# Two-layer Perceiver: the low halves of the split keys are subtracted by VectorE instead of GpSimd

**Trace summary.** The page is one execution under the profiler, slowest core; times in us unless marked ns, Lnnn a source line. Parts: engine busy times, 40 slices in busy tenths (PEclk is TensorE's granted clock), DMA queues, the critical chain, the costliest instruction groups (busy, mean ns, idle before and its releaser), DMA issues. The chain is left out here.

```text
span 1710.1 us, 24898 instructions
## 1 busy us (share of the span) xinstructions
PE 1618.4 (95%) x7938; PEld 708.7 (41%) x7938; DVE 1098.0 (64%) x1755; ACT 695.0 (41%) x1305; POOL 1096.2 (64%) x484
## 2 busy tenths in 40 slices
PE   7799999999999999999999999999999999999998
PEld 7433332333323323233233332333656554666554
DVE  4667657675676756766667557668555677654776
ACT  1344445444454444544544445444324420424320
POOL 1189999999999999999999999992101200001300
PEclk9799999999999999999999999999999999999999
DMA  9243222232222232322223222110621100021000
GB/s 290 79 139 77 60 73 73 56 79 72 74 70 61 60 88 58 76 59 65 81 56 76 64 73 72 51 41 15 265 53 24 25 1 13 14 57 22 10 1 25
DMA packets 122346, 113.21 MB, mean 66 GB/s; under 512 B 74954, under 2 KB 104978, under 8 KB 121044
## 3 DMA queue, kind: packets, MB, share of 16 engines
q1 hardware_dynamic: 122292, 112.50, 24.1%
HBM read 44.43 MB, written 2.16 MB: 27 GB/s over the span
## 5 line engine op out<-in xcount | busy, mean ns | idle before, releaser
L446 POOL TENSOR_TENSOR shared<-shared 128x1024 f32<-128x1024 f32 x372 | 920.0, 2473 | 38.4 <-ACT shared L509 11.3
L579 DVE TENSOR_REDUCE maxes<-m_bank 128x1 f32<-128x801 f32 (+1 forms) x512 | 482.5, 984 | 345.9 <-PE m_bank L700 345.7
L509 ACT ACTIVATE shared<-s_bank 128x512 f32<-128x512 f32 (+1 forms) x832 | 470.1, 596 | 528.2 <-PE s_bank L721 515.7
L732 PE MATMUL v_bank<-shared,kv_both 128*64 128x512 f32 (+1 forms) x1664 | 395.6, 603 | 0.0
L718 PE MATMUL s_bank<-q_both,k_both 128*128 128x512 f16 (+1 forms) x832 | 323.0, 388 | 24.7 <-ACT shared L509 24.7
L721 PE MATMUL s_bank<-q_shift,k_one 65*128 65x512 f16 (+1 forms) x832 | 317.6, 382 | 1.6 <-DMA q_shift<-shift_row 1.6
L718 PEld LDWEIGHTS s_bank<-q_both,k_both 128*128 128x128 f16 (+1 forms) x832 | 81.0, 97 | 352.6 <-ACT shared L509 234.7
L1178 POOL TENSOR_TENSOR xs<-xs,xmax 128x512 f32<-128x512 f32 x32 | 33.4, 1042 | 256.6 <-DVE xmax L1397 256.6
L732 PEld LDWEIGHTS v_bank<-shared,kv_both 128*64 128x64 f32 (+1 forms) x1664 | 103.9, 136 | 205.9 <-issue 169.9
L700 PE MATMUL m_bank<-k_one,q_max 64*128 64x512 f16 (+2 forms) x512 | 132.0, 338 | 11.5 <-DVE maxes L579 10.1
L700 PE MATMUL m_bank<-k_both,q_max 64*128 64x512 f16 (+2 forms) x512 | 132.1, 338 | 0.0
(11 more groups left out here) (173 smaller groups left out, 1638.2 us busy)
## 6 DMA issues: line engine op xcount, KB each, us to landing
kv_both<-kv_next SPq DMA_DIRECT2D x32, 416.0 KB, 2.7
k_both<-k_turned SPq DMA_DIRECT2D x32, 400.2 KB, 3.3
raw<-in_ctx SPq DMA_DIRECT2D x32, 384.0 KB
q_both<-q_hi SPq DMA_DIRECT2D x128, 64.0 KB, 2.0
k_one<-k_turned SPq DMA_DIRECT2D x32, 200.1 KB, 3.0
wo<-in_wo SPq DMA_DIRECT2D x2, 2048.0 KB, 10.4
q_max<-q_hi SPq DMA_DIRECT2D x64, 64.0 KB, 1.8
q_shift<-q_lo SPq DMA_DIRECT2D x64, 64.0 KB, 2.0
```

Source lines behind the costliest of these rows:

```text
L446: pool.tensor_tensor(sums[j][0:rows(k), :, :], before[0:rows(k), :, :], probs[k % RING][0:rows(k), :, :], ALU.add).then_inc(sum_added, 1)
L509: act.activation(probs[k % RING][0:n_rows, half, :], s_bank[u % 2][0:n_rows, :], ACT.Exp).then_inc(exp_done, 1)
L579: dve.tensor_reduce(maxes[:, g, part:part + 1], m_bank[r][:, 0:end - first], AX.X, ALU.max).then_inc(max_taken, 1)
L732: last = pe.matmul(v_bank[DC * half:DC * half + DC, :], kv[j][0:rows(t), t, :], probs[t % RING][0:rows(t), half, :], start=(t == 0), stop= ...
```

**Timings so far.**

- median of 3 runs: 1711.16 us (1709.65 to 1714.15)
- the profiled execution: 1711.91 us, its span 1710.1 us
- busy, share of the span: PE 95%, DVE 64%, POOL 64%, ACT 41%
- POOL, 100 to 200 us of the span: busy 96.47 of 100 us
- PE, 100 to 200 us of the span: busy 95.51 of 100 us

**Computes.**

```python
kv_rope = kv_c * cos[None] + _rotate_half(kv_c) * sin[None]
q_r = jnp.einsum('bshq,hqr->bhsr', q_big, W_qr)
k_r = jnp.einsum('bld,hdr->bhlr', kv_rope, W_kr)
scores = jnp.einsum('bhsr,bhlr->bhsl', q_r, k_r)
attn = jax.nn.softmax(scores, axis=-1)
ctx_c = jnp.einsum('bhsl,bld->bhsd', attn, kv_rope)
```

**Patch.** The subtraction `key_lows` moves from GpSimd's list to VectorE's. In the loop it stood between two additions (ahead of addition 3 in even batches, 6 in odd ones). It now stands ahead of maximum step 4 in even batches, where the rope products follow it, and ahead of step 5 in odd batches. For the first two batches it stands after the first rope products, and between two maxima.

```diff
-ROPE_K, KEY_LOW_K = (1, 1), (3, 6)
+ROPE_K = (1, 1)
+KEY_LOW_STEP = (4, 5)
...
-            def key_lows(n, j):
-                pool.wait_ge(key_high, n + 1)
-                pool.tensor_tensor(k_split[:, :, 0, :], kv_next[j][:, :, :], k_split[:, :, 1, :], ALU.subtract).then_inc(key_low, 1)
-
...
-                        if exists(b + 2) and k == KEY_LOW_K[j]:
-                            key_lows(b + 2, j)
...
                 rope(n, n)
-                key_lows(n, n)
...
+            def key_lows(n, j):
+                dve.wait_ge(key_high, n + 1)
+                dve.tensor_tensor(k_split[:, :, 0, :], kv_next[j][:, :, :], k_split[:, :, 1, :], ALU.subtract).then_inc(key_low, 1)
+
...
                         if j == 0 and behind and s == OUT_STEP:
                             add_out(i - 1)
+                        if exists(b + 2) and s == KEY_LOW_STEP[j]:
+                            key_lows(b + 2, j)
                         if exists(b + 3) and s == PRODUCT_STEP[j]:
                             rope_products(b + 3, 1 - j)
                         if exists(b + 1) and s < STEPS_MAX:
...
             rope_products(0, 0)
+            key_lows(0, 0)
             normalise_rows(2)
...
                 query_lows(0, piece)
+                if piece == 1:
+                    key_lows(1, 1)
                 for s in range(4 * piece, 4 * piece + 4):
                     take_max(0, s)
```

**Effect.** Run time went up by 4.0%.

The changed kernel took 1781.53 us (1780.51 to 1781.68, 4 runs) beside 1711.83 us before: 1.0402 times as long, 95% interval 1.0390 to 1.0415, so 69.7 us lost. The profiled execution took 1780.51 us, its span 1778.7 us. The prediction was 1750 us with a range to 1778 us.

The account below looks back on a forecast made before the run. The prediction took TensorE to bound the first attention. A maximum 3.3 us later over 15 pairs gave 50 us, less 9 returned: about +40 us, so 1750 us, range 1719 to 1778.

Parts of the forecast that it names:

- The hold-up between VectorE and GpSimd: Even batch: VectorE waits for GpSimd's running addition, the next addition for VectorE; the subtraction takes over a 2 us wait.
- The order: Even batch: a pending addition (2.39 us) comes between subtraction and rope products, maximum 3.3 us later; otherwise 0.95 us a pair.
- The odd batch: The subtraction fits an idle 1.08 us ahead of a maximum, unless waiting for an addition adds up to 1.5 us a pair.
- the delay of the maximum: Even batch: the maximum comes 3.3 us later and the delay passes to TensorE, 50 us over 15 pairs.
- The 9 us returned: First attention: taking the 1.77 us subtraction off GpSimd returns at most about 9 us, from exponentials' 9.2 us lost to additions.

**Why the prediction was right in its direction and short in its size.**

The main cause: in the even batches the subtraction and the rope products, issued one after the other on VectorE ahead of a maximum that TensorE needs, each wait for a running addition of GpSimd. They take 6.84 us together where the products alone took 3.83 us. TensorE stands 3.25 us for that maximum, and around most of these stands its granted clock falls to half. With the subtraction put back on GpSimd in the even batches alone, 5.6 us of the 69.7 us were left. With four of GpSimd's additions left out there, the two instructions took 1.01 and 1.88 us and the kernel 1708.73 us.

Point by point:

- *The hold-up between VectorE and GpSimd* was right. It was read from one 3.91 us among 1.89 us for the same instruction, and from additions that lasted longer beside it. The Trainium skill, page "SBUF — State Buffer", section "SBUF: two separate sides", states it: a pair of SBUF ports is shared by the two engines as an exclusive lock for a whole instruction, and a VectorE instruction with two SBUF inputs needs it against a GpSimd one that reads SBUF. By that rule the trace agrees: 2.96 us beside additions, 1.01 us without.
- *The order* was right: a waiting addition comes between two VectorE instructions that follow each other. The maximum was forecast 3.3 us later and came 3.0 us later in 13 of the 15 pairs. In the first and the last pair the subtraction was issued as an addition ended; it took 1.02 us and TensorE stood 1.33 us.
- *The odd batch* came out as the likelier case that was forecast: the subtraction took 1.07 us in the gap and cost nothing. The gap ahead of the maximum was given as the reason, but it also needed the subtraction to be issued some 0.2 us before an addition ended. No row of GpSimd was read for that, so this part was luck.
- *The step that failed: the delay of the maximum was taken as TensorE's whole loss, 50 us for 15 pairs.* The sum had no term for what the stand does to TensorE's clock. The 13 pairs with the long stand took 906.5 us before, 946.7 us where matmuls of zeros filled the stands and the clock stayed at 1.00, and 970.2 us in the changed kernel: 40.2 us are the wait and 23.5 us the clock. One fall behind a stand cost 1.64 us: from the end of the stand to the fourth score matmul behind it took 4.78 us (623.59 to 628.37), and 3.14 us for the same instructions behind a filled stand (617.64 to 620.78). A fall within the stand cost 2.3 to 2.6 us. With the stands filled the whole kernel took 1764.85 us in place of 1781.53 us. The Trainium skill, page "TensorE: Matmul & The Clock Gate", Part 1, tells of two levels, 1.2 and 2.4 GHz, the lower one after idleness; the trace agrees, with 0.50 and 1.00 granted around 11 of the 13 stands, while two saw no fall.
- *The 9 us returned* failed too. ScalarE's waits for GpSimd (9.2 us) were counted as time of the kernel. One of them alone was 3.71 us, early on; from 280 us on ScalarE waited 0.38 us about once a pair. With the odd subtractions off GpSimd it still waited 0.38 us, and a pair took 69.78 us as before. In the changed kernel these waits even rose to 38.8 us, as the additions that VectorE had stretched ended later.

So 40.2 us of wait and 23.5 us of clock in the 13 pairs, and 4.9 us in the first and the last, which no run took apart, make the 68.6 us by which the two profiled executions differ. The forecast of 50 less 9 lies near the 40.2 us by luck: too much wait and a return that never came cancel each other. What put the time above the range is the clock: with it given back by the matmuls of zeros, the kernel lay inside the range.

**What to carry to other kernels.**

Before an elementwise instruction with both inputs in SBUF goes from GpSimd to VectorE, count it with what GpSimd runs at that moment: two such instructions in a row, ahead of something that TensorE waits for, can each cost the rest of a GpSimd instruction. How much depends on when they are issued: 2.96 us for the subtraction just after the start of an addition, 1.07 us just before the end of one. Moved work that fits a gap (here the odd batch) may still gain nothing when the relieved engine was on nobody's path. And where a change lets TensorE stand for some microseconds, look at the granted clock in the stand and behind it, and add what it costs.

**What the runs showed of the hardware.**

- One and the same stand of about 3.25 us came out in three ways in one execution: in seven pairs the clock fell within the stand (75.1 to 75.6 us a pair), in four 0.7 to 1.4 us after the matmuls had resumed (74.4 us), in two not at all (72.8 us). A model of the loss that gives each pair the same price is wrong in detail. What decides between the three stays open.
- The fall within the stand came 0.9 to 1.6 us before the matmuls resumed. So those for the maximum took 0.61 us at once, where they took 0.39 us when the fall came later.
- Matmuls of zeros, 14 of about 0.22 us, kept the clock at 1.00 through the 13 pairs (150.84 to 1097.51 us).
- In the start the clock differed between kernels: over 60 to 100 us the mean clock was 0.81 in the changed kernel and 0.70 in the variant with filled stands and in the one with the even subtractions back on GpSimd, whose instructions up to there are almost the same. What decides it stays open.
